# Writing the bf16 copies of gate and up in later passes

### What is the reference?

```python
x = layernorm(x + attention(x, w_qkv, w_out, alpha, beta))     # DIM = 1024, float32
wg, wu, wd = (w.astype(x.dtype) / 127 for w in (w_gate, w_up, w_down))   # int32, HIDDEN = 3072
h = silu(x @ wg.T) * (x @ wu.T)
x = layernorm(x + h @ wd.T)
```

### Which lines change?

The pass in which the copy of a gate or up chunk is written moves from 0 (even chunks) and 1 (odd chunks) to 2 and 3. Up to that pass the chunk is cast from int32. Gate has 42 casts in place of 18 and 54 loads in place of 78, and up the same. The number of stores stays at 12 for each. `d_last`, for the down weights, is as before.

```diff
 def g_last(m):
 
-    return m % 2
+    return 2 + m % 2
 
 
 def u_last(m):
 
-    return m % 2
+    return 2 + m % 2
```

### What does the profiler show before the change?

The page is one execution under the profiler, slowest core; times in us unless marked ns, Lnnn a source line. Parts: engine busy times, 40 slices in busy tenths (PEclk is TensorE's granted clock), DMA queues, the critical chain, the costliest instruction groups (busy, mean ns, idle before and its releaser), DMA issues.

```text
span 1678.6 us, 23062 instructions; the slowest of 8 cores (1670.6 to 1678.6 us)
## 1 busy us (share of the span) xinstructions
PE 1593.3 (95%) x7247; PEld 721.7 (43%) x7394; DVE 914.4 (54%) x1166; ACT 698.4 (42%) x812; POOL 87.7 (5%) x160
## 2 busy tenths in 40 slices
PE   5888889899989999999999999999999999999998
PEld 2333334344434444444444444444444444444443
DVE  5987663357535576455754476455764466612212
ACT  3535661245532456136542165423662345511412
POOL 3010101201000010001000010000100000000000
PEclk9999999999999999999999999999999999999999
DMA  9995999999968576565665665755765645353841
GB/s 181 213 205 146 169 198 190 205 236 221 230 204 196 171 217 184 157 174 163 194 179 159 173 194 165 187 154 160 226 176 154 174 144 192 114 158 82 280 135 51
DMA packets 161448, 298.35 MB, mean 178 GB/s; under 512 B 67123, under 2 KB 67124, under 8 KB 161332
## 3 DMA queue, kind: packets, MB, share of 16 engines
q1 hardware_dynamic: 138868, 236.04, 47.3%
q0 software_dynamic: 22464, 60.83, 21.1%
HBM read 283.19 MB, written 46.14 MB: 196 GB/s over the span
## 4 chain that ended last, share of the span: by engine, by line
PE 80%; DMA 9%; ACT 5%; SPq 3%; issue 2%; POOL 0%; DVE 0%; ACTq 0%; DVEq 0%; POOLq 0%
PE C_ps L798 16%; PE D_ps L798 15%; PE A_ps L781 11%; PE D_ps L924 8%; PE C_ps L924 8%; PE B_ps L781 5%; PE C_ps L901 5%; PE D_ps L901 5%; DMA ring<-wq 3%; SPq L538 2%; DMA wu_buf<-wu 2%; ACT junk L1042 1%; ACT L1079 1%; DMA ring<-wo 1%; PE B_ps L861 1%
## 5 line engine op out<-in xcount | busy, mean ns | idle before, releaser
L798 PE MATMUL C_ps<-y1T,wg_buf 128*128 128x512 bf16 x1501 | 359.7, 379 | 19.2 <-ACT sgb L1079 10.7
L798 PE MATMUL D_ps<-y1T,wu_buf 128*128 128x512 bf16 x1509 | 363.4, 381 | 11.8 <-DMA wu_buf<-wu 6.0
L1215 DVE TENSOR_TENSOR hbuf<-D_ps,sgb 128x512 bf16<-128x512 f32 x192 | 131.0, 684 | 213.0 <-PE D_ps L798 119.5
L1079 ACT ACTIVATE sgb<-C_ps,cv_sb 128x512 bf16<-128x512 f32 x192 | 129.2, 686 | 260.4 <-PE C_ps L798 259.5
L798 PEld LDWEIGHTS C_ps<-y1T,wg_buf 128*128 128x128 bf16 x1536 | 149.1, 98 | 202.2 <-issue 24.8
L798 PEld LDWEIGHTS D_ps<-y1T,wu_buf 128*128 128x128 bf16 x1536 | 150.7, 98 | 194.5 <-issue 15.9
L1042 ACT ACTIVATE junk<-work,stat 128x1024 bf16<-128x1024 f32 x60 | 68.8, 1147 | 346.0 <-DVE stat L1200 218.4
L924 PE MATMUL D_ps<-ring,hbuf 128*128 128x512 bf16 x611 | 182.7, 379 | 0.7
L924 PE MATMUL C_ps<-ring,hbuf 128*128 128x512 bf16 x611 | 182.7, 379 | 0.7
L781 PE MATMUL A_ps<-xT,wq_buf 128*128 128x512 bf16 x785 | 180.8, 380 | 1.2 <-issue 0.5
L901 PE MATMUL C_ps<-ring,concat 128*128 128x512 bf16 x469 | 141.7, 382 | 10.5 <-DMA ring<-wo 5.1
(11 more groups left out here) (171 smaller groups left out, 1367.3 us busy)
## 6 DMA issues: line engine op xcount, KB each, us to landing
wg_buf<-wg_s SPq DMA_DIRECT2D x78, 512.0 KB, 4.0
wu_buf<-wu_s SPq DMA_DIRECT2D x78, 512.0 KB, 4.8
ring<-wd_s SPq DMA_DIRECT2D x150, 256.0 KB, 2.8
wq_buf<-wq_s SPq DMA_DIRECT2D x72, 512.0 KB, 4.0
ring<-wo_s SPq DMA_DIRECT2D x112, 256.0 KB, 3.0
out<-work POOLq DMA_DIRECT2D x28, 512.0 KB, 8.6
wg_buf<-wg POOLq DMA_DIRECT2D x18, 512.0 KB, 10.8
wu_buf<-wu POOLq DMA_DIRECT2D x18, 512.0 KB, 13.7
```

The lines of the kernel that those rows point to most:

```text
L798: m = t.matmul(ps[:, U % 2 * 512:U % 2 * 512 + 512], wbuf[:, woff + ki * 128:woff + (ki + 1) * 128], y1T[:, ki * ST:(ki + 1) * ST], start= ...
L1079: s.activation(sgb[U % 4][:], C_ps[:, U % 2 * 512:U % 2 * 512 + 512], AF.Silu, scale=cvap("inv127")).then_inc(a_sil, 1)
L1215: v.tensor_tensor(hbuf[:, a * ST:(a + 1) * ST], D_ps[:, U % 2 * 512:U % 2 * 512 + 512], sgb[U % 4][:], OP.mult).then_inc(v_h, 1)
```

### How fast was the old version?

| | before |
|---|---|
| time, median of 3 | 1683.34 us |
| profiled execution | 1680.55 us, span 1678.6 us |
| TensorE matmul busy | 1593.3 us, 95% |
| VectorE busy | 914.4 us, 54% |
| ScalarE busy | 698.4 us, 42% |
| TensorE 0 to 500 us, of each 100 | 75.2, 83.8, 90.7, 94.6, 91.7 us |
| TensorE 500 to 1400 us, of each 100 | 98.8 to 99.2 us |
| HBM read, written | 283.19 MB, 46.14 MB |
| casts of gate, of up chunks | 18 and 18; median 10.8 and 13.7 us to landing |
| bf16 loads of gate, of up chunks | 78 and 78; median 4.0 and 4.8 us to landing |

### What was expected?

The prediction took TensorE to bound the kernel and summed 1683.3 - 11.3 (early waits gone) + 2 (more casts in pass 1) + 18.4 (losses in passes 2 and 3) = 1692 us, range 1672 to 1711 us.

### Faster or slower?

Run time went up by 3.7%.

The changed kernel is slower: the ratio to the kernel before is 1.0372 (95% interval 1.0314 to 1.0430). Two of its four executions had a die at a lower clock and are left out; the other two took 1745.45 and 1749.44 us, against 1676.01 to 1685.46 us in four executions of the kernel before. The profiled one took 1749.44 us, and its slowest core 1747.9 us.

What follows compares the result with a forecast made beforehand.

Steps and rivals of the forecast that it cites:

- That TensorE bounds the kernel, so that late DMAs show as its waits: Whole kernel: TensorE sets the end, being busy for 98.75 of 100 us from pass 2 on, so any loss lies on the path.
- That the early passes win: 11.3 us of waits behind stores go, and 2 us come back for casting all 24 chunks of pass 1: Pass 1: TensorE's waits of 6.7 us (gate loads) and 4.6 us (first out-projection load) go; 24 casts give back 2 us.
- That what comes in passes 2 and 3 costs 18.4 us: Added casts and stores cost TensorE 7.1 and 4.2 us in pass 2 and 7.1 us in pass 3.
- The sum by DMA shares: Passes 2 and 3: 52 and 37 us more DMA time raise shares from 0.63 and 0.62 to about 1.0 and 0.9.
- The way to the other side: Passes 2 and 3: casts stay ahead using spare DMA time, only early waits go, 1672 us; chance of over 0.5% faster 0.22.

### Why was the prediction wrong?

The prediction said slower, 1692 us, within 1672 to 1711 us. The direction came out, and the size was off by a factor of seven: 1.0372 in place of 1.005.

**The main cause.** In passes 0 and 1 a stream of casts (int32 weights converted to bf16 in GpSimd's queue) now ran beside the DMA transposes of x in SyncE's queue, which make the transposed x for the first key projection of the next pass. In the kernel before, every second gate and up chunk of pass 1 and every one of pass 2 was a load in SyncE's queue, and those of pass 1's first chunk stood there behind the transposes of pass 0; the cast after them waited for a store in that queue. The change made these loads casts in GpSimd's queue and took the stores away, and nothing put the casts behind the transposes any more. The transposes of pass 0 took 62.4 us beside 1277 packets of casts in place of 17.6 us beside 252, and those of pass 1 took 53.9 us in place of 5.6 beside none (medians of the cores). TensorE stood 59.8 us for the transposed x on the slowest core. When casts and transposes were kept from running together in passes 0 to 2, with all the added casts and the moved stores still in place, the kernel took 0.9973 (0.9950 to 0.9997) of the time before: the whole loss of 3.7% was gone.

**That TensorE bounds the kernel, so that late DMAs show as its waits.** Right. Its added waits for DMA make 62.3 of the 69.3 us between the slowest cores of the two kernels.

**That the early passes win: 11.3 us of waits behind stores go, and 2 us come back for casting all 24 chunks of pass 1.** This is the step that failed. The 11.3 us did go: TensorE no longer waited 4.6 us for the first out-projection load of pass 1, nor 6.7 us for its gate loads. But the 2 us, for which the prediction gave no row, stood in the place of what the casts did to the transposes: 31.9 us of waiting at the end of pass 0 and 27.9 us at the end of pass 1 on the slowest core. The prediction took the store and the loads in SyncE's queue as cost alone, and did not ask what their order kept apart. At the end of pass 0 of the kernel before, GpSimd issued no cast for 27.86 us: until 260.61 us because the next chunk was a load and the slot of the one after it was still in use, and then until 268.60 us for a store that stood behind the transposes. Four stores added to the changed kernel, so that the first cast of passes 1 and 2 again had to wait for one behind the transposes, are more DMA work and brought it from 1.0372 down to 1.0132 (1.0077 to 1.0187). Holding the first three casts of a pass until the transposes had landed brought 1.0095 (1.0062 to 1.0129). So passes 0 and 1, forecast to win 9 us, lost 50.0: the waits of TensorE for DMA in that part of the run were 73.7 us (59.8 + 11.1 + 2.8) in place of 23.7 us (6.7 + 6.0 + 5.1 + 4.6 + 1.3).

**That what comes in passes 2 and 3 costs 18.4 us.** Of the right order, somewhat high. From 560 to 960 us the changed kernel waited 12.3 us for gate and up chunks (6.5 + 2.6 + 2.0 + 1.2), and the kernel before none in the same part of its run. With casts and transposes kept apart it was 14.0 us, so the collision is not needed for it. Nearly half of the 14.0 us (5.4 + 1.2) were waits for loads of copies in pass 3, where odd chunks are cast and stored and even ones loaded: the pattern of pass 1 before, whose waits of that kind the prediction had booked as gone. Which of casts, stores and their order in the queues makes these 14.0 us was not tested. The kernel with both kept apart came out at 0.9973 in spite of them because it waited only 3.4 us from 100 to 560 us, in place of 23.7; it was also rid of the collision that the kernel before has in pass 0.

**The sum by DMA shares.** The prediction added engine time per chunk, 3.05 us for a cast and 1.76 us at most for a load or store, and read TensorE's loss from the share that came out. Its own rows spoke against that: in pass 1 of the kernel before, TensorE lost more at a DMA share of 0.83 (91.67 us busy of 100) than at 0.99 (94.56). Nor do such prices hold for the mix: a 256-byte packet of a transpose took 29 ns on average when nearly alone (260 to 265 us before) and 430 ns beside casts (270 to 275 us after). In the stretch from 225 to 310 us the kernel before had a DMA share of 1.07 and moved 194 GB/s, and the kernel after had 1.05 and moved 97 (first before, then after):

```profile
225.00:310.00 85.00, 73.97 (x321) 32.57 (x326) 33.48 (x40) 23.67 (x25) 10.02 (x19) 0.94 1.07 194
```

```profile
225.00:310.00 85.00, 44.26 (x185) 18.82 (x183) 15.08 (x18) 23.08 (x24) 5.28 (x10) 0.74 1.05 97
```

**The balance.** The added waits for DMA were 50.0 us in passes 0 and 1 and 12.3 us behind them, of 69.3 us between the two profiled spans. A part of the rest is matmuls at the lower clock after a wait: two groups of 16 took 5.76 and 5.67 us in place of 3.47, and the 16 after an 8.8 us wait for a cast 6.2 us in place of 3.5. But the kernel before had such groups too. Matmuls over 550 ns took 17.4 us more than at 380 ns each after and 14.1 before on the slowest cores (medians of the cores 19.6 and 14.1), so this explains some 3 to 6 us, an estimate. The remainder is open.

**The way to the other side**, that the casts stay ahead of TensorE, only the early waits go and the time is 1672 us, comes near the 1674 to 1685 us of the kernel with casts and transposes kept apart, but not by that mechanism: 14.0 us of late chunks stayed there.

### What carries over to other kernels?

Two in-order queues give an order that no line of code states: what stands behind a transfer in its queue, or waits for something that does, cannot run beside it. Before moving a transfer to another queue, or taking a store or a wait away, ask what that order kept apart and what will run in the gap. Look for the transfer that had the engines to itself (here transposes that took 5.6 us in pass 1), and say in the code that it must have them, with a wait of its own. A DMA share near 1 with half the GB/s of other stretches was the sign of the collision here.

### What did the runs show of the hardware that was not expected?

DMA transposes took up to eleven times as long with casts in flight beside them. The four transposes of 512 tokens took 5.5 to 5.7 us beside no cast packets, 17.6 us beside 252, 26 to 33 us beside 512, 53.9 us beside 1179 and 62.4 us beside 1277 (medians of the cores). That is 40 to 53 ns more for each cast packet, or 5 to 7 us a chunk, an estimate, where a chunk took 3.05 us of all engines on average over the kernel before. The count is not independent of the time, since a longer transpose meets more packets; that fewer casts make it shorter is shown by the runs that held casts back. Plain copies in place of six of the casts of gate and up disturbed too, but less: 43.4 us in place of 62.4 in pass 0, in one execution. What in the chip the two contend for was not separated.

The Trainium skill's page "DMA: Bandwidth & Descriptors", section "Rules for kernel authors", says that "A transpose next to ordinary DMAs needs nothing". It stands there beside rules against corrupted data; for the time the measurement here says otherwise, by 62.4 us against 5.6. The same page, section "Queues, rings and completion order", says that an engine takes the queues that have work in turn, packet by packet. No run here shows in which order the engines served the two queues.
